# Score matmuls for the row maximum on 64 of the array's 128 rows, two groups in each pair

## What was changed

Of each pair of heads in a half (eight heads, two groups), the first now comes from the even group and the second from the odd one. The matmul reads only the 64 partitions on which the group's high keys lie: partitions 0 to 63 for the first head of a pair, 64 to 127 for the second. The low part of the keys no longer enters the scores that the maximum is taken of; `scores_t` is as before. The columns of `smax` follow the new order of heads. The order of instructions and the waits stay.

```diff
@@ row_max (VectorE)
                                              op0=ALU.add, op1=ALU.max,
-                                             accum_out=smax[:, h // HH, S + h % HH + i:S + h % HH + i + 1])\
+                                             accum_out=smax[:, h // HH, S + h % HH // 2 + HG * i:
+                                                            S + h % HH // 2 + HG * i + 1])\
                        .then_inc(max_ready, 1)
@@ score (TensorE)
                 at(pe, max_ready, H * b + h - 1)
-                g, j = h // HG, h % HG
-                mm(bank[0:S, h % 2, 0:SK + 1], qb[s][0][:, g, j, :], keys[:, s, g, :], start=True, stop=True)\
+                i, j = h % 2, h % HH // 2
+                g, own = 2 * (h // HH) + i, slice(i * GP, (i + 1) * GP)
+                mm(bank[0:S, i, 0:SK + 1], qb[s][0][own, g, j, :], keys[own, s, g, :], start=True, stop=True)\
                     .then_inc(s_done, 1)
```

## The computation

```python
def _L0_xattn_ref(q, k, v, mask, Wq, bq, Wk, bk, Wv, bv):
    B, S, D = q.shape                                  # 8, 112, 256
    qh = _head_split(q @ Wq.T + bq)                    # 16 heads of 16
    kh = _head_split(k @ Wk.T + bk)                    # k is the context, 375 tokens
    vh = _head_split(v @ Wv.T + bv)
    scores = jnp.einsum('bhqd,bhkd->bhqk', qh, kh) / np.sqrt(D_K).astype(np.float32)
    scores = jnp.where(mask == 0, -jnp.inf, scores)
    probs = jax.nn.softmax(scores, axis=-1)
    probs = jnp.where(jnp.isnan(probs), 0.0, probs)
    out = jnp.einsum('bhqk,bhkd->bhqd', probs, vh)
    return out.transpose(0, 2, 1, 3).reshape(B, S, D)

x = x + _L0_attn_ref(_layernorm(x), ...)
x = x + _L0_xattn_ref(_layernorm(x), ctx_1024, ctx_1024, mask_Bx1xSxS2_ik1, ...)
x = x + _L0_ffn_ref(_layernorm(x), ...)
```

## Where the time went without the edit

| | |
|---|---|
| time, median of 3 | 832.88 us (829.73 to 834.91) |
| span of the profiled execution | 841.6 us |
| mean granted TensorE clock | 0.955 |
| TensorE matmuls busy | 800.4 us (95%) x4148 |
| VectorE busy | 415.3 us (49%) x756 |
| ScalarE busy | 252.2 us (30%) x444 |
| GpSimd busy | 325.1 us (39%) x357 |
| chain that ended last | PE 87%, DVE 8%, issue 2% |

### Profiler output for the unedited kernel

The page is one execution under the profiler, slowest core; times in us unless marked ns, Lnnn a source line. Parts: engine busy times, 40 slices in busy tenths (PEclk is TensorE's granted clock), DMA queues, the critical chain, the costliest instruction groups (busy, mean ns, idle before and its releaser), DMA issues.

```text
span 841.6 us, 11670 instructions
## 1 busy us (share of the span) xinstructions
PE 800.4 (95%) x4148; PEld 718.4 (85%) x4148; DVE 415.3 (49%) x756; ACT 252.2 (30%) x444; POOL 325.1 (39%) x357
## 2 busy tenths in 40 slices
PE   4979978999999999799999999999999999999996
PEld 2759757898999989799999999999999999999995
DVE  3993465654565566234453353444543534544535
ACT  2244432444244324132222222222222222222220
POOL 1643365634554444012253353342433533422521
PEclk9979999999999998579999999999999999999999
DMA  9340000000000000015220122022102202210001
GB/s 233 110 150 27 1 0 1 27 27 27 26 0 26 0 0 2 0 46 206 75 76 26 52 75 75 0 75 75 41 34 75 75 0 75 75 63 12 0 0 44
DMA packets 22155, 40.63 MB, mean 48 GB/s; under 512 B 1549, under 2 KB 11661, under 8 KB 21746
## 3 DMA queue, kind: packets, MB, share of 16 engines
q1 hardware_dynamic: 22130, 40.31, 15.0%
HBM read 39.36 MB, written 0.95 MB: 48 GB/s over the span
## 4 chain that ended last, share of the span: by engine, by line
PE 87%; DVE 8%; issue 2%; ACT 1%; POOL 1%; DMA 0%; DVEq 0%; ACTq 0%; POOLq 0%
PE bank L1095 41%; PE bank L1400 18%; PE bank L1246 8%; PE bank L1205 3%; PE bank L1162 3%; PE bank L1227 2%; PE bank L1231 2%; PE bank L1228 2%; PE bank L1068 2%; PE bank L1118 1%; DVE keys L752 1%; PE bank L1051 1%; DVE scored L873 1%; PE bank L1083 1%; DVE stats L704 1%
## 5 line engine op out<-in xcount | busy, mean ns | idle before, releaser
L1095 PE MATMUL bank<-qhl,whi 128*128 128x448 f32 x1024 | 296.0, 371 | 2.9 <-DVE qhl L944 2.9
L459 POOL TENSOR_TENSOR wlo<-raw,whi 128x256 fp32r<-128x256 f32 x192 | 141.7, 767 | 292.5 <-ACT whi L611 292.5
L1095 PEld LDWEIGHTS bank<-qhl,whi 128*128 128x128 f32 x1024 | 195.6, 191 | 19.0 <-issue 3.3
L970 DVE TENSOR_TENSOR hid<-bank,sg 128x896 f32<-128x896 f32 x64 | 69.8, 1091 | 260.9 <-PE bank L1095 243.5
L1095 PE MATMUL bank<-qhl,wlo 128*128 128x448 f32 x512 | 189.7, 371 | 0.0
L611 ACT ACTIVATE whi<-raw 128x256 fp32r<-128x256 f32 x192 | 66.0, 407 | 235.2 <-PE bank L1400 235.2
L1095 PEld LDWEIGHTS bank<-qhl,wlo 128*128 128x128 f32 x512 | 98.0, 191 | 8.0
L1246 PEld LDWEIGHTS bank<-vs,prob 125*112 125x112 f32 x768 | 94.5, 187 | 5.5 <-DVE x3T L830 1.5
L1400 PE MATMUL bank<-hhi,wlo 128*128 128x448 f32 x252 | 92.6, 367 | 0.0
L1400 PE MATMUL bank<-hlo,whi 128*128 128x448 f32 x252 | 92.4, 367 | 0.0
L1400 PE MATMUL bank<-hhi,whi 128*128 128x448 f32 x252 | 92.0, 365 | 0.0
(11 more groups left out here) (154 smaller groups left out, 955.3 us busy)
## 6 DMA issues: line engine op xcount, KB each, us to landing
raw<-gate SPq DMA_DIRECT2D x16, 512.0 KB, 4.5
raw<-up SPq DMA_DIRECT2D x16, 512.0 KB, 5.3
raw<-down SPq DMA_DIRECT2D x16, 512.0 KB, 6.2
cwb<-cw_dram SPq DMA_DIRECT2D x1, 3584.0 KB, 11.1
cxt<-context SPq DMA_DIRECT2D x8, 375.0 KB, 3.4
wsq<-square SPq DMA_DIRECT2D x4, 512.0 KB, 16.0
raw<-ff SPq DMA_DIRECT2D x2, 1024.0 KB, 21.9
mask_in<-mask SPq DMA_DIRECT2D x8, 164.1 KB, 3.2
```

The costliest lines, as they stand in the source:

```text
L459: ins = pool.tensor_tensor(chunk(wlo, n % RING, what), raw_chunk(n // 4, n % 4, what), chunk(whi, n % RING, what).bitcast(F32), ALU.subtract)
L970: dve.tensor_tensor(hid[:, :].rearrange("p (h t) -> p h t", h=2), pair(2), sg[:, n % 2, :].rearrange("p (h t) -> p h t", h=2), ALU.mult).t ...
L1095: last = mm(o, w, m, start=i == 0, stop=i == n - 1)
```

## Forecast, written ahead of the run

TensorE was taken to bound the attention. Side-by-side pairs win 11.5 us, mode changes cost 6 to 10 us, leaving a gain of 1 to 5, taken as about 3: 830 us, range 818 to 844.

## On the chip

The edit cost 3.7% of the run time.

| | before | after |
|---|---|---|
| median | 833.89 us (829.73 to 842.83, 4 runs) | 863.95 us (861.38 to 873.55, 4 runs) |
| ratio | | 1.037 (1.032 to 1.043) |
| profiled execution, its span | 842.83, 841.6 us | 861.38, 859.6 us |
| mean granted clock, profiled execution | 0.955 | 0.944 |

The kernel became 3.7% slower, about 30 us. Ratios leave out slow executions (here those over 1.5% above the fastest of their kernel, such as the 842.83 us of before), while medians are of all.

A forecast was written before the change was run, and what follows sets the result against it.

The forecast's parts named there:

- TensorE bounds the attention: Attention stretch, 200 to 226 us: TensorE is busy 25.41 of 26 us, so time added there is paid whole.
- VectorE has slack: Row maxima: VectorE sat idle 42.5 us until score matmuls delivered, while these waited only 9.2 us for it.
- The busy share it began from: TensorE busy 25.41 of 26 us between 200 and 226 us, and the same in the stretches beside it.
- Side by side: The 64 score pairs: two matmuls on different rows and banks save one pitch of 0.18 us each, 11.5 us.
- A change of mode: Between whole-array and half-array work, twice for each score pair: 0.05 to 0.08 us each, 6 to 10 us in all.
- the case for the other side: Around score pairs: every change exposes the full 0.17 us, 21.8 us less 11.5 won, 843 us; slower by over 1%: 0.3.
- The clock is a possible further loss: Near the 18 matmuls of 17 columns: stretches of lower granted clock could lengthen; no size given.
- fewer busy columns: Reason given for the possible clock loss: fewer busy columns near the matmuls of 17 columns; no size given.

## Looking back

### Why the prediction was wrong

The prediction was a small gain, 830 us with 818 to 844. The kernel went from 833.9 to 864.0 us.

**Main cause: TensorE's clock.** With the score matmuls on 64 rows the granted clock is at 1.2 GHz for more of the time, above all around the runs of value matmuls. The mean clock of the changed kernel's four runs was 0.937, that of 19 runs of the kernel before 0.974. Two comparisons show that it is the half-array matmuls and not the longer steps around them:

- With the 16 of 64 pairs that stand beside the 18 value matmuls back on 128 rows, and the other 48 still on 64, the kernel took 841.6 us instead of 864.0 (1.007 times before instead of 1.037, each against before on its own chip) and the mean clock was 0.972. The steps at these 16 pairs had grown by only about 1 us in all.
- Two kernels with as many changes of array mode and equal steps at the pairs (1.13 and 1.14 us, 1.43 and 1.43 us) took 865.5 and 851.7 us, at 0.943 and 0.968. The slower one has both score matmuls of each pair on the same 64 rows; the faster one has them on 128 rows, with a 64-row matmul of 16 columns ahead. In their profiled executions the scores' stage took 238.3 us at 0.87 against 225.6 us at 0.95.

How much of the 30 us the clock takes is an estimate. The 29 runs of before and of the kernel with the matmuls put back on 128 rows, which do the same work, give 5.8 us for each 0.01 of mean clock, 4.9 without the two slowest, and 13 runs of before on another chip give 8.2. So 0.037 is 18 to 30 us; the 8 us below leave 22 for it.

**Second cause: changes between whole-array and half-array work.** In the changed kernel the stretch from the matmul ahead of a pair to the second one behind it, with 0.17 us already won by running side by side, is longer than before by 0.21 us between transposed-score matmuls, those of 448 columns (0.97 against 0.76, 16 pairs), 0.13 us behind value matmuls (28 pairs), 0.19 us ahead of them (7 pairs) and 0.02 us between them (7 pairs). Over these 58 of the 64 pairs that is 8 us.

Step by step:

- *TensorE bounds the attention, so what is added there is paid whole, and VectorE has slack.* Right. In the stage of the scores TensorE was busy 218.5 of 223.5 us, and VectorE's wait for scores grew from 42.5 to 46.3 us. The busy share it began from, 25.41 of 26 us, is that of one stretch; over the whole stage before it was 201.6 of 211.6.
- *Side by side, the two save one pitch of 0.18 us a pair, 11.5 us in all.* Right in kind, a little high in sum: between transposed-score matmuls two matmuls take 0.42 us on different rows and 0.59 us on the same rows, 0.17 us less. The pairs with value matmuls on both sides won nothing (0.82 us either way), so about 9 us were won.
- *A change of mode costs 0.05 to 0.08 us, 6 to 10 us in all.* Too low by about half. Two changes cost 0.29 us around a small 64-row matmul and 0.37 us around a pair that does not run side by side, so 0.15 to 0.19 us each, where transposed-score matmuls are on both sides. Behind value matmuls it is 0.10 to 0.15 us each, and between them almost nothing. In all that is 12 us for the small matmul (the two kernels' times differ by 11) and 17 us for the pairs. The full 0.17 us at every change, put under the case for the other side, was nearer: 17 less 9 is a loss of 8 us and 842 us, where that case had 843. The Trainium skill, "TensorEngine Tiling (Array Packing)", section "Key Properties", says that changing the tiling mode drains the engine; the steps of 0.15 to 0.19 us agree.
- *The clock is a possible further loss, given no time.* This is the step that failed most: a term of some 20 us was put at nothing, and the range, which ended at 844 us, had no room for it. The observation that it rested on, 376 columns in 0.31 instead of 0.18 us behind 18 small matmuls, showed the very place. The changed kernel has the clock at 1.2 GHz from 196 to 206 us, from the first half-array pair on, and the 18 value matmuls took 3.54 us where they had taken 1.98. The reason given, fewer busy columns, is not the one that the runs show: with both heads on the same 64 rows the columns stream one after another as before, and the clock was as low (0.943). The Trainium skill, "TensorE: Matmul & The Clock Gate", section "What's actually happening", says that a block watching how busy the array has recently been sets its clock. The traces agree that the clock follows what TensorE has just done. But matmuls were in flight for no smaller share of the scores' stage than before (218.5 of 223.5 us, before 201.6 of 211.6), and the clock still fell, with less of the array at work.

Some small misreadings changed little. The step behind a matmul of 448 columns was taken as 0.20 us where the row it named has 0.21, so 0.16 us and not 0.17 was hidden, and the 376 columns took 0.18 us at full clock, not 0.17. And the lower end of the range, 818 us, lies further below 833 than the 11.5 us that could be won.

It is not the changes of mode that take the clock: with a small 64-row matmul ahead of each whole-array pair it was 0.968, and with that matmul on 128 rows 0.972. So it is the rows that the long matmuls use. Whether the chip counts rows in use, or the work that the data in them causes, was not separated: the 64 rows left out held the low part of the keys.

Three things stay open. First, the traces find only 12 to 15 of the 30 us in the scores' stage (223.5 us, against 211.6 and 208.3 in two executions with the matmuls on 128 rows), and 8 of them are the longer steps. So the clock's 22 us rest on the medians and mean clocks of the runs; the traces locate 4 to 7 of them. The rest lies in stages where nothing was changed. The stretch from the last score to the last value matmul took 30.0 us in the changed kernel, and 29.0 and 20.7 us in those two, so it varies by 8 us without the change; whether half-array matmuls make the longer case more frequent was not followed. Second, half rows on the 16 pairs alone gave 837 to 856 us in four runs, too wide to say what they cost by themselves. Third, the kernel with both heads on the same rows should have been 9 us above the changed one and was 1.5 us above it, in four runs each that spread over 9 and 12 us.

### What to carry to other kernels

Half-array matmuls between whole-array ones must save more than two changes of mode, 0.2 to 0.37 us in most places here; a single pair saves 0.17. Leave them whole, or group many of them between two changes, which no run here tried. And price a change of a TensorE-bound stage at the clock too: look in the timeline for where the clock falls in the kernel before, and ask what the change does to the matmuls just ahead of it, since 16 of the 64 pairs, those beside the 18 value matmuls, gave back 22 of the 30 us when they alone were put back on 128 rows.

### What the runs showed of the hardware

- Two matmuls of 376 columns on rows 0 to 63 and 64 to 127, into two banks, take 0.42 us together, as long as a single one (median 0.422); on the same rows they take 0.59, both at 2.4 GHz.
- A change to 64-row work and back costs 0.29 to 0.37 us between long matmuls on the whole array, 0.20 to 0.29 us behind matmuls of 17 columns, and 0.02 to 0.04 us with those on both sides.
- A long matmul on 64 rows keeps TensorE's clock up less well than the same columns on 128: mean clock 0.943 against 0.968 at equal steps, worth 14 us of 851. Rows in use and the data in them were not told apart.
- The time of this kernel follows its mean clock from run to run: 830.7 us at 0.978 and 844.7 us at 0.959 for the same kernel, the one with 128 rows and the new order.
